# Storing the direct rows channel by channel, interleaved with the strips

## The chip, the cores and the metric

The kernel runs on one core of one Trainium2 chip. The metric is the device time of one execution in microseconds (us), the median over the runs of a kernel.

## The reference

The input `x` is 1 x 16 x 2048 x 2048 in f32 (268 MB). It is normalised in 8 groups of two channels, and a layer with 15 weight matrices over the 2-D index set is added to it. Cut to what matters:

```python
def _gn(v, G=8, eps=1e-5):            # mean and variance over two channels and all of H, W
    g = v.reshape(B_, G, C_ // G, H_, W_)
    return ((g - mean(g)) / jnp.sqrt(var(g) + eps)).reshape(v.shape)

# layer: for each of 15 partitions of {row in, col in, row out, col out} one 16 x 16 matrix W:
#   Y[o,i,j] += W^T X[c,i,j], W^T X[c,j,i], and terms of row sums, column sums, diagonal, total
x = x + layer(_gn(x), weights, bias)
```

So each output position (i, j) needs x[:, i, j] and x[:, j, i], one 32-to-16 product over channels, and vectors that come from row sums, column sums and the diagonal.

## The kernel before

**Two passes.** The first 620 us read x once in tiles of 128 rows for the statistics. Some 80 us of small work on the vectors follow. The second pass reads x again and writes the output.

**Blocks.** The second pass walks over blocks of 256 x 256 positions (`B`): first 28 blocks off the diagonal (`PAIR_BLOCKS`), where a block (r, s) also produces the block (s, r), then 8 on the diagonal (`DIAG_BLOCKS`). A pair block needs 4 MB of x at (r, s), loaded as *direct rows* into partitions 0 to 63 of `mixed_in`, and 4 MB at (s, r), loaded as *strips* into partitions 64 to 127 of `turned`, which VectorE transposes in 32 x 32 pieces into `mixed_in` (`turn`, L680). TensorE mixes both with one 128 x 128 matrix and adds the vectors (`mix_block`, L584 and L590); its output has the turned result in partitions 0 to 63 and the direct result in partitions 64 to 127.

**Units and pieces.** A block is 8 units (`UNITS`) of 8 x 4 rows; two units are a piece, so there are 4 pieces (`PIECES`) to a block. Partition `c * 4 + q` of a half holds channel c and the rows whose number is q modulo 4 (`Q` = 4), 16 rows of 256 columns of them in a piece. `result` has two slots of one piece each, and `kk % 2` picks the slot.

**Who does what.** SyncE issues the strip loads, a whole block ahead (`load_strips`, L324). ScalarE issues the direct loads (`load_rows`, L285): those for the piece after next go out once TensorE has mixed the second unit of a piece, between the evictions of its first and its second unit. ScalarE also evicts PSUM into `result` (`evacuate_block`, L497) and counts `evacuated` up. Before the first unit of a piece it waits until the slot of `result` has been stored (`direct_stored[slot]`). VectorE transposes the lower half of `result` back into `turned` (`turn_back`, L779), counting `taken` up; ahead of a block's unit 0 it waits until the strips of the block before last have been stored out of the same half of the double buffer (`turned_stored[par]`). Behind each turn-back it turns the unit four ahead. GpSimd issues all stores of the pair blocks (`block_stores`): the direct rows of this block (L281) and the strips of the block before (L359). In the diagonal blocks ScalarE issues the direct stores, and the change leaves those as they are.

**Order of the stores before.** Per piece GpSimd issues four strip transfers of the block before, waits for the eviction of this piece, and issues four transfers of direct rows. A transfer of direct rows takes one `q`: 16 partitions (one of each channel), 16 rows, 1 KB a row, 256 KB. A strip transfer takes one channel: 32 partitions x 8 x 1 KB, 256 KB. GpSimd's transfers go through one DMA queue, in order. In x and the output a channel is 16 MB and a row 8 KB.

Of the kernel before, what the change touches and what calls it, by code (L numbers as in the profile page):

```python
# [14 lines left out]
C = 16  # L15
# [18 lines left out]
Q = 4  # L34
H = C * Q
LOWER, UPPER = 0, H
B = 256
NB = N // B
M_BLOCK = B // Q
M_UNIT = 8  # L40
UNIT = M_UNIT * B
UNITS = M_BLOCK // M_UNIT
PIECE = 2 * UNIT
PIECES = UNITS // 2
# [4 lines left out]
PAIR_BLOCKS = BLOCKS - DIAG_BLOCKS  # L49
ROWS_PIECE = 2 * M_UNIT * Q  # L50
FREE = 2
LEAD = 4
PIECE_DMAS = Q * 16
ALL_DIAGONAL = DIAG_BLOCKS * PIECES // 2 * PIECE_DMAS
ALL_DIRECT = PAIR_BLOCKS * PIECES // 2 * PIECE_DMAS
STRIP_DMAS = SB * 2 * 16
DIAG_STRIP_DMAS = (SB - ROWS_PIECE // 32) * 2 * 16

# [48 lines left out]
def program(nc, x, weights, bias, consts, out):  # L107
    with ExitStack() as ctx:
        def sb(name, shape, dt=F32):
            return ctx.enter_context(nc.sbuf_tensor(name, shape, dt))  # L110

        def sem(name):
            return ctx.enter_context(nc.semaphore(name))
# [4 lines left out]
        result = sb("result", [P, 2 * PIECE + B])  # L118
# [83 lines left out]
        direct_stored = [sem(f"direct_stored{k}") for k in range(2)]  # L202
        diagonal_stored = [sem(f"diagonal_stored{k}") for k in range(2)]
# [4 lines left out]
        out_m = out.rearrange("c (m q) s -> c m q s", q=Q)  # L208
# [18 lines left out]
        def direct_dram(t, at_block, kk, rr, diag):  # L227
            r, s = at_block
            c0 = first_col(diag, kk)
            return t[:, bass.ds(r * M_BLOCK + kk * 2 * M_UNIT, 2 * M_UNIT), rr, bass.ds(s * B + c0, B - c0)]  # L230

        def piece_side(t, base, kk, rr, diag):
            slot = kk % 2
            v = t[base + rr:base + H:Q, slot * PIECE:(slot + 1) * PIECE].rearrange("p (m s) -> p m s", s=B)
            return v[:, :, first_col(diag, kk):]

        def strip_width(diag, b, own):

            return (b * 32 // ROWS_PIECE + own) * ROWS_PIECE if diag else B
# [9 lines left out]
        def channel_dram(t, at_block, c):  # L249
            r, s = at_block  # L250
            return t[c, bass.ds(s * B, B), bass.ds(r * B, B)].rearrange("(b s) r -> s b r", s=32)

        def channel_side(base, par, c):
            lo = base + 32 * (c // C8)
            return turned[lo:lo + 32, par, :].rearrange("p (b c r) -> p b c r", b=SB, c=C8)[:, :, c % C8, :]
# [13 lines left out]
        def unit_cols(k):  # L269

            return ((k // 2) % 2) * PIECE + (k % 2) * UNIT

        def wait_if(eng, semaphore, value):

            if not isinstance(value, int) or value > 0:
                eng.wait_ge(semaphore, value)

        def store_piece(eng, at_block, kk, diag):
            stored = diagonal_stored if diag else direct_stored
            for rr in range(Q):  # L280
                eng.dma_start(direct_dram(out_m, at_block, kk, rr, diag),  # L281
                              piece_side(result, UPPER, kk, rr, diag)).then_inc(stored[kk % 2], 16)
# [71 lines left out]

        @block.gpsimd
        def _(pool):
            def store_channels(at_block, par, cs):
                for c in cs:
                    pool.dma_start(channel_dram(out, at_block, c), channel_side(LOWER, par, c)).then_inc(turned_stored[par], 16)  # L359

            def store_strips(at_block, par, bs, diag):
                for b in bs:
                    w = strip_width(diag, b, 0)
                    if w == 0:
                        continue
                    for h in range(2):
                        pool.dma_start(turned_dram(out, at_block, b, h, w), strip_side(LOWER, par, b, h, w)).then_inc(turned_stored[par], 16)  # L367

            def diagonal_block_stores(p, par):
                here = place(pool, p, True)  # L370
                pool.wait_ge(taken, p * UNITS + (UNITS - 2 + FREE))
                store_strips(here, par, range(SB), True)

            def block_stores(p, par, first=False):

                here = place(pool, p, False)
                if not first:
                    behind = place(pool, p - 1, False)
                    pool.wait_ge(taken, p * UNITS + FREE)
                for kk in range(PIECES):  # L380
                    if not first:
                        store_channels(behind, 1 - par, range(4 * kk, 4 * kk + 4))
                    pool.wait_ge(evacuated, p * UNITS + (2 * kk + 2 + FREE))
                    store_piece(pool, here, kk, False)

            block_stores(0, 0, first=True)
            with pool.Fori(0, PAIR_BLOCKS // 2 - 1) as i:
                block_stores(i * 2 + 1, 1)
                block_stores(i * 2 + 2, 0)
            block_stores(PAIR_BLOCKS - 1, 1)  # L390
            pool.wait_ge(taken, PAIR_BLOCKS * UNITS + FREE)
            store_channels(block_of(PAIR_BLOCKS - 1, False), 1, range(C))
            with pool.Fori(PAIR_BLOCKS // 2, BLOCKS // 2) as i:
                diagonal_block_stores(i * 2, 0)
                diagonal_block_stores(i * 2 + 1, 1)
            for slot in range(2):
                pool.wait_ge(diagonal_stored[slot], ALL_DIAGONAL)
                pool.wait_ge(direct_stored[slot], ALL_DIRECT)
                pool.wait_ge(turned_stored[slot], PAIR_BLOCKS // 2 * STRIP_DMAS + DIAG_BLOCKS // 2 * DIAG_STRIP_DMAS)
# [3 lines left out]
        def _(act):  # L403
# [62 lines left out]
            def evacuate_block(p, par, diag=False, next_diag=False, last=False):  # L466
                first_diag = isinstance(p, int) and p == PAIR_BLOCKS
                here = place(act, p, diag)
                following = None if last else place(act, p + 1, next_diag)
                act.wait_ge(bias_ready, p * 2 + 2)  # L470
                for k in range(UNITS):
                    act.wait_ge(mixed, p * UNITS + (k + 1))
                    if k % 2 == 1 and (k < 4 or not last):
                        for rr in range(Q):
                            if k < 4:
                                load_rows(act, here, k // 2 + 2, rr, diag)
                            else:
                                load_rows(act, following, k // 2 - 2, rr, next_diag)
                    if k == 1 and isinstance(p, int) and p < 2:
                        act.wait_ge(along_ready, 2 if p == 0 else 4)  # L480
                    if k == 1 and not last:
                        act.wait_ge(evacuated, p * UNITS + FREE)
                        bias_slices(p + 1, 1 - par, next_diag)
                    if k % 2 == 0:

                        slot, before = (k // 2) % 2, p * (2 * PIECE_DMAS) + (k // 4) * PIECE_DMAS
                        if not diag:
                            wait_if(act, direct_stored[slot], before)
                        elif first_diag and k < 4:
                            act.wait_ge(direct_stored[slot], ALL_DIRECT)  # L490
                        else:
                            act.wait_ge(diagonal_stored[slot], before - ALL_DIRECT)
                        wait_if(act, taken, p * UNITS + k)
                    banks = psum[:, 4 * (k % 2):4 * (k % 2) + 4, :].rearrange("p b (m s) -> p (b m) s", s=B)
                    for m in range(M_UNIT):
                        lo, c0 = unit_cols(k) + m * B, first_col(diag, k // 2)
                        one = nc.scalar.activation(result[:, lo + c0:lo + B], banks[:, m, c0:], ACT.Identity,  # L497
                                                   bias=per_row_now[:, par, k * M_UNIT + m:k * M_UNIT + m + 1])
                    one.then_inc(evacuated, 1)
                    if diag and k % 2 == 0:  # L500
                        if k > 0:
                            store_diagonal_piece(p, k // 2 - 1)
                        elif not first_diag:
                            store_diagonal_piece(p - 1, PIECES - 1)
# [17 lines left out]
        def _(pe):  # L522
# [50 lines left out]
            def mix_block(p, par, diag=False):  # L573
                for k in range(UNITS):
                    if k % 2 == 0:
                        pe.wait_ge(direct_loaded[(k // 2) % 2], p * (2 * PIECE_DMAS) + (k // 4 + 1) * PIECE_DMAS)
                    pe.wait_ge(turned_ready, p * UNITS + (k + 1))
# [267 lines left out]
```

## Time and profile before

| | |
|---|---|
| median of 3 runs | 3536.71 us (3533.06 to 3551.18) |
| the profiled execution's own time | 3530.16 us |
| its span | 3528.5 us |
| TensorE / VectorE / ScalarE / GpSimd busy | 55% / 48% / 36% / 16% of the span |
| moved by DMA | 815.22 MB, mean 231 GB/s |
| HBM read / written | 545.59 MB / 268.44 MB |

The span runs from the first instruction to the end of the last within the profiled execution; its own time is 1.7 us longer. Engine shares are averages over both passes. DMA shares are means over the core's 16 DMA engines, and a share near 1 says that they nearly always had a packet under way, not that they moved bytes at their best rate: the rate stands beside the share.

### The profile page before, as it was taken

The numbers are of one execution on the slowest core, as the hardware profiler recorded it, in microseconds if no ns is written. First come the engines' busy times: TensorE is split into PE (matmuls) and PEld (weight loads), VectorE is DVE, ScalarE is ACT, GpSimd is POOL, SyncE is SP. The second block draws the span as 40 slices with busy tenths as digits, with TensorE's granted clock in tenths as the row PEclk, the third lists the DMA queues.
The fourth block names the chain that finished last, engine by engine and source line by source line (L and its number), as shares of the span: only waits on it lengthen the run. The fifth ranks groups of instructions, "written<-read, shape, count | busy, mean of one in ns | idle before, by whom it ended". The sixth has DMA issues, their size and how long they took to land.

```text
span 3528.5 us, 26778 instructions
## 1 busy us (share of the span) xinstructions
PE 1951.2 (55%) x5594; PEld 715.9 (20%) x5594; DVE 1706.0 (48%) x2150; ACT 1254.9 (36%) x2840; POOL 572.1 (16%) x996
## 2 busy tenths in 40 slices
PE   6667666755455555455555654555455554444543
PEld 0000000222122222222222221222122221222222
DVE  7777777544344444434444444444444443332332
ACT  5666566433232333322323323333222322222322
POOL 0000000012222222212222222222122222011001
PEclk7666666677677777777777777777777777666776
DMA  9999999799989999999999999999999999778787
GB/s 406 421 421 422 421 421 421 202 187 203 188 220 200 197 223 214 209 193 207 204 185 215 214 199 211 214 225 225 188 200 200 210 211 177 136 142 145 130 133 100
DMA packets 462584, 815.22 MB, mean 231 GB/s; under 512 B 66062, under 2 KB 369166, under 8 KB 429710
## 3 DMA queue, kind: packets, MB, share of 16 engines
q0 software_dynamic: 76288, 247.53, 35.2%
q1 hardware_dynamic: 195856, 409.30, 34.3%
q10 hardware_dynamic: 190334, 157.36, 23.3%
q14 instruction: 86, 0.70, 0.1%
q8 instruction: 20, 0.33, 0.0%
HBM read 545.59 MB, written 268.44 MB: 231 GB/s over the span
## 4 chain that ended last, share of the span: by engine, by line
DMA 57%; PE 19%; ACT 9%; ACTq 7%; issue 6%; DVE 0%; SPq 0%; POOLq 0%; POOL 0%; DVEq 0%
DMA mixed_in<-in_x 39%; PE psum L584 15%; DMA turned<-in_x 11%; DMA out<-result 8%; ACTq L285 6%; ACT mixed_in L427 5%; ACT result L497 4%; PE psum L590 3%; ACTq L281 2%; ACT mixed_in L422 0%; PE psum L567 0%; PE psum L565 0%; ACT result L424 0%; PE psum L561 0%; SPq L294 0%
## 5 line engine op out<-in xcount | busy, mean ns | idle before, releaser
L584 PE MATMUL psum<-mixed_in,mix 128*128 128x512 f32 (+3 forms) x2304 | 1275.1, 710 | 1318.2 <-DMA mixed_in<-in_x 1031.4
L497 ACT ACTIVATE result<-psum,per_row_now 128x256 f32<-128x256 f32 (+3 forms) x2304 | 830.2, 471 | 1824.3 <-PE psum L590 972.6
L779 DVE STREAM_TRANSPOSE turned<-result 64x2048 f32<-64x2048 f32 x224 | 516.0, 2303 | 1160.5 <-ACT result L497 1153.4
L584 PEld LDWEIGHTS psum<-mixed_in,mix 128*128 128x128 f32 x2304 | 542.4, 248 | 1938.8 <-issue 1721.3
L680 DVE STREAM_TRANSPOSE mixed_in<-turned 64x2048 f32<-64x2048 f32 (+3 forms) x288 | 613.2, 2130 | 69.6 <-DMA turned<-in_x 61.4
L281 POOL DMA_DIRECT2D out<-result x448 | 253.5, 566 | 2380.6 <-ACT result L497 2357.6
L530 PE MATMUL psum<-turned,result 128*32 128x512 f32 x2048 | 428.7, 926 | 213.4 <-DMA turned<-in_x 213.4
L634 DVE BATCH_NORM_STATS2 result<-turned 128x6 f32<-128x512 f32 x640 | 394.7, 679 | 0.0
L590 PE MATMUL psum<-along_now,spread 96*128 96x512 bf16 (+3 forms) x1152 | 281.1, 368 | 0.0
L359 POOL DMA_DIRECT2D out<-turned x448 | 262.3, 586 | 70.1 <-issue 50.7
L422 ACT ACTIVATE mixed_in<-turned 128x2048 bf16<-128x2048 f32 x96 | 183.4, 1910 | 230.4 <-DMA turned<-in_x 230.3
L427 ACT ACTIVATE mixed_in<-turned,result 128x2048 bf16<-128x2048 f32 x96 | 191.1, 1992 | 1.0
L530 PEld LDWEIGHTS psum<-turned,result 128*32 128x32 f32 x2048 | 48.3, 130 | 593.6 <-DMA turned<-in_x 591.7
L789 DVE STREAM_TRANSPOSE turned<-result 64x1536 f32<-64x1536 f32 (+2 forms) x48 | 59.4, 1237 | 222.2 <-ACT result L497 222.0
L590 PEld LDWEIGHTS psum<-along_now,spread 96*128 96x128 bf16 x1152 | 115.0, 101 | 212.8 <-issue 147.7
L630 DVE SCALAR_TENSOR_TENSOR result<-turned,result 128x128 f32<-128x128 f32 x256 | 72.0, 281 | 156.2 <-DMA turned<-in_x 155.8
L367 POOL DMA_DIRECT2D out<-turned x96 | 56.1, 585 | 482.6 <-DVE result L772 414.8
L765 DVE TENSOR_TENSOR diag_add<-on_diag,mask 64x32 f32<-64x32 f32 x64 | 12.1, 189 | 158.5 <-ACT result L497 157.9
L454 ACT COPY per_row_now<-per_row 128x64 f32 (+1 forms) x36 | 8.8, 244 | 163.9 <-issue 142.2
L640 DVE BATCH_NORM_AGGREGATE result<-result 128x2 f32<-128x24 f32 x160 | 23.8, 216 | 0.0
L630 DVE DVE_READ_ACCUMULATOR result<-turned,result 128x1 f32 x256 | 21.1, 82 | 0.0
L427 ACT ACTIVATION_READ_ACCUMULATOR mixed_in<-turned,result 128x1 f32 x96 | 17.9, 187 | 0.0
(96 smaller groups left out, 150.6 us busy)
## 6 DMA issues: line engine op xcount, KB each, us to landing
turned<-in_x SPq DMA_DIRECT2D x256, 1024.0 KB, 14.3
turned<-in_x SPq DMA_DIRECT2D x480, 256.0 KB, 23.4
mixed_in<-in_x ACTq DMA_DIRECT2D x472, 256.0 KB, 15.5
out<-result POOLq DMA_DIRECT2D x448, 256.0 KB, 14.2
out<-turned POOLq DMA_DIRECT2D x448, 256.0 KB, 16.6
out<-result ACTq DMA_DIRECT2D x32, 256.0 KB, 9.8
turned<-in_x SPq DMA_DIRECT2D x32, 192.0 KB, 11.9
mixed_in<-in_x ACTq DMA_DIRECT2D x32, 192.0 KB, 17.2
```

The source lines that it names most:

```text
L281: eng.dma_start(direct_dram(out_m, at_block, kk, rr, diag), piece_side(result, UPPER, kk, rr, diag)).then_inc(stored[kk % 2], 16)
L285: eng.dma_start(piece_side(mixed_flat, LOWER, kk, rr, diag), direct_dram(x_m, at_block, kk, rr, diag)).then_inc(direct_loaded[kk % 2], 16)
L359: pool.dma_start(channel_dram(out, at_block, c), channel_side(LOWER, par, c)).then_inc(turned_stored[par], 16)
L422: nc.scalar.activation(act_junk[:, n, :], tiles[:, k, :], ACT.Identity, accum_out=act_sums[:, 0, n:n + 1]).then_inc(sums_made, 1)
L427: nc.scalar.activation(act_junk[:, N_ACT + n, :], tiles[:, k, :], ACT.Square, bias=act_means[:, n:n + 1], scale=-1.0, accum_out=act_sums[: ...
L497: one = nc.scalar.activation(result[:, lo + c0:lo + B], banks[:, m, c0:], ACT.Identity, bias=per_row_now[:, par, k * M_UNIT + m:k * M_UNIT ...
L530: one = nc.tensor.matmul(psum[32 * j:32 * j + 32, 4, :], const["pick"][:, c:c + 32], tiles[:, g % RING1, j * BANK:(j + 1) * BANK], start=F ...
L584: nc.tensor.matmul(banks[j], mix[:, :], mixed_flat[:, lo:lo + BANK].rearrange("p (m s) -> p m s", s=B)[:, :, c0:], start=True, stop=False, ...
L590: one = nc.tensor.matmul(banks[j], spread[0:VP, :], along_now[:, par, c0:].unsqueeze(1).to_broadcast([VP, units_m, B - c0]), start=False, ...
L634: one = v.bn_stats(chunk_stats[:, k, j, :], tiles[:, k, j * BANK:(j + 1) * BANK])
L680: v.transpose(unit_side(mixed_flat, UPPER, k, c0).rearrange("p m (b s) -> p m b s", s=32), unit_strips(UPPER, par, k, c0 // 32)).then_inc( ...
L779: return v.transpose(unit_strips(LOWER, par, k, 0), unit_side(result, LOWER, k, 0).rearrange("p m (b s) -> p m b s", s=32))
```

## The change

GpSimd no longer stores the direct rows of a piece in 4 transfers, one for each `q` over all channels, but in 16, one for each channel over all four `q`: 4 partitions, 16 rows in each, 1 KB a row, 64 KB. The strips of the block before keep their form, but one strip transfer now follows each four channel transfers, and all of them stand behind the wait for the piece's eviction. The counts that others wait for follow (`PIECE_STORES`, 16 transfers a piece).

```diff
-ALL_DIRECT = PAIR_BLOCKS * PIECES // 2 * PIECE_DMAS
+PIECE_STORES = C * 16
+ALL_DIRECT = PAIR_BLOCKS * PIECES // 2 * PIECE_STORES
...
+            def store_row_channels(at_block, kk, cs):
+                r, s = at_block
+                for c in cs:
+                    rows = out_m[c, bass.ds(r * M_BLOCK + kk * 2 * M_UNIT, 2 * M_UNIT), :, bass.ds(s * B, B)]
+                    slot = result[UPPER + c * Q:UPPER + (c + 1) * Q, (kk % 2) * PIECE:(kk % 2 + 1) * PIECE]
+                    pool.dma_start(rows.rearrange("m q s -> q m s"), slot.rearrange("p (m s) -> p m s", s=B)).then_inc(direct_stored[kk % 2], 16)
...
                 for kk in range(PIECES):
-                    if not first:
-                        store_channels(behind, 1 - par, range(4 * kk, 4 * kk + 4))
                     pool.wait_ge(evacuated, p * UNITS + (2 * kk + 2 + FREE))
-                    store_piece(pool, here, kk, False)
+                    for n in range(4):
+                        store_row_channels(here, kk, range(4 * n, 4 * n + 4))
+                        if not first:
+                            store_channels(behind, 1 - par, [4 * kk + n])
...
-                            wait_if(act, direct_stored[slot], before)
+                            wait_if(act, direct_stored[slot], pieces * PIECE_STORES)
```

On GpSimd, the last pair block (written out behind the loop), first two pieces, before the change; `result` holds the direct rows, `turned` the strips, and the shapes are partitions x rows x columns:

```order
L359 DMA out<-turned 32x8x256 [waits taken]
L359 DMA out<-turned 32x8x256 x3
L281 DMA out<-result 16x16x256 [waits evacuated]
L281 DMA out<-result 16x16x256 x3
L359 DMA out<-turned 32x8x256 x4
```

The same place after the change:

```order
L363 DMA out<-result 4x16x256 [waits evacuated,taken]
L363 DMA out<-result 4x16x256 x3
L367 DMA out<-turned 32x8x256
L363 DMA out<-result 4x16x256 x4
L367 DMA out<-turned 32x8x256
```

The first strips of the block before no longer go ahead of the wait for the eviction, and each of them has four small transfers ahead of it.

On GpSimd, the end of the same block, before:

```order
L281 DMA out<-result 16x16x256 [waits evacuated]
L281 DMA out<-result 16x16x256 x3
L359 DMA out<-turned 32x8x256 x4
L281 DMA out<-result 16x16x256 [waits evacuated]
L281 DMA out<-result 16x16x256 x3
L359 DMA out<-turned 32x8x256 [waits taken]
```

And after:

```order
L363 DMA out<-result 4x16x256 [waits evacuated]
L363 DMA out<-result 4x16x256 x3
L367 DMA out<-turned 32x8x256
L363 DMA out<-result 4x16x256 x4
L367 DMA out<-turned 32x8x256
L363 DMA out<-result 4x16x256 x4
L367 DMA out<-turned 32x8x256
L363 DMA out<-result 4x16x256 x4
L367 DMA out<-turned 32x8x256
L367 DMA out<-turned 32x8x256 [waits taken]
```

The last four strips of the block before (behind the third piece's direct rows in the first listing) are now issued only after this block's last eviction, each behind four transfers of direct rows; the last transfer of direct rows has 18 others ahead of it instead of 3.

## Rows read from the trace of the kernel before

**Rows 1.** The page: span, and DMA busy tenths in 40 slices.
```profile
span 3528.5 us, 26778 instructions
DMA  9999999799989999999999999999999999778787
```

**Rows 2.** The page's chain that ended last, shares of the span.
```profile
DMA 57%; PE 19%; ACT 9%; ACTq 7%; issue 6%; DVE 0%; SPq 0%; POOLq 0%; POOL 0%; DVEq 0%
DMA mixed_in<-in_x 39%; PE psum L584 15%; DMA turned<-in_x 11%; DMA out<-result 8%; ACTq L285 6%; ACT mixed_in L427 5%; ACT result L497 4%; PE psum L590 3%; ACTq L281 2%; ACT mixed_in L422 0%; PE psum L567 0%; PE psum L565 0%; ACT result L424 0%; PE psum L561 0%; SPq L294 0%
```

**Rows 3.** Windows by stage; the last two columns are DMA share and GB/s.
```profile
0.00:620.00 620.00, 413.22 (x1972) 46.66 (x1976) 462.54 (x1352) 376.54 (x422) 0.20 (x4) 0.67 1.01 419
...
700.00:3010.00 2310.00, 1247.43 (x2731) 517.36 (x2729) 1040.79 (x460) 698.21 (x1870) 515.74 (x896) 0.75 0.94 205
3010.00:3528.50 518.50, 233.07 (x708) 134.24 (x708) 158.92 (x224) 145.90 (x500) 56.12 (x96) 0.67 0.79 130
```

**Rows 4.** Waits over the span: total us, times, longest us.
```profile
POOL out L281 <- ACT result L497: 2357.6, 111, 708.0
...
PE psum L584 <- DMA mixed_in<-in_x: 1031.4, 103, 32.2
...
ACT result L497 <- DMA out<-result: 81.4, 17, 10.1
...
DVE turned L779 <- DMA out<-turned: 6.6, 1, 6.6
```

**Rows 5.** Line L281: duration ns min/median/max, first and last start; landing.
```profile
L281 POOL DMA_DIRECT2D out<-result x448: 563/566/679, 708.6 to 2957.1; - x150
...
DMA to landing us min/median/max: 2.5/13.2/32.8
```

**Rows 6.** The page's DMA issues: KB each, median us from issue to landing.
```profile
out<-result POOLq DMA_DIRECT2D x448, 256.0 KB, 14.2
out<-turned POOLq DMA_DIRECT2D x448, 256.0 KB, 16.6
```

**Rows 7.** Windows in one pair block, cut where GpSimd's queue passes between kinds.
```profile
1500.70:1515.10 14.40, 10.01 (x24) 3.98 (x22) 0.77 (x1) 1.94 (x5) 2.19 (x4) 0.86 0.89 168
1515.10:1525.40 10.30, 2.35 (x3) 1.18 (x4) 6.45 (x3) 4.66 (x13) 1.09 (x2) 0.50 0.91 197
1531.90:1542.40 10.50, 2.51 (x8) 0.77 (x6) 6.38 (x3) 4.31 (x12) 1.03 (x2) 0.81 1.01 178
1542.40:1548.70 6.30, 1.66 (x2) 0.84 (x3) 2.84 (x2) 0.00 (x0) 3.57 (x7) 0.50 1.01 237
1548.70:1557.40 8.70, 8.70 (x20) 3.62 (x19) 0.12 (x1) 3.03 (x8) 0.00 (x0) 0.81 0.97 201
1557.40:1567.70 10.30, 0.95 (x5) 0.21 (x3) 4.30 (x2) 3.03 (x8) 1.71 (x4) 0.74 0.94 251
1567.70:1579.40 11.70, 9.65 (x18) 4.15 (x19) 4.80 (x3) 2.01 (x6) 2.89 (x5) 0.65 1.08 179
1579.40:1588.00 8.60, 2.25 (x8) 0.70 (x6) 4.73 (x3) 4.04 (x11) 0.00 (x0) 0.89 0.92 227
```

**Rows 8.** Timeline of GpSimd at a block's last piece: start us, us.
```profile
1588.58 2.35 POOL L281 DMA_DIRECT2D out<-result  x4 [16.92 <-ACT result L497]
1592.26 2.51 POOL L359 DMA_DIRECT2D out<-turned  x4 [1.32 <-issue]
```

**Rows 9.** Timeline of ScalarE there: a block's unit 7, the next block's unit 2.
```profile
1584.82 3.03 ACT L497 ACTIVATE result<-psum,per_row_now 128x256 f32<-128x256 f32 x8 [4.41 <-issue]
...
1613.03 3.03 ACT L497 ACTIVATE result<-psum,per_row_now 128x256 f32<-128x256 f32 x8 [6.41 <-PE psum L590]
```

**Rows 10.** Timeline of VectorE there, the next block's first turn-back.
```profile
1598.88 2.30 DVE L779 STREAM_TRANSPOSE turned<-result 64x2048 f32<-64x2048 f32 x1 [6.35 <-ACT result L497]
```

**Rows 11.** Timeline of TensorE there, the next block's unit 4.
```profile
1628.95 6.15 PE L584 MATMUL psum<-mixed_in,mix 128*128 128x512 f32 x8 [11.66 <-DMA mixed_in<-in_x]
```

**Rows 12.** The page's groups: the diagonal strips' stores, 64 to 192 KB each.
```profile
L367 POOL DMA_DIRECT2D out<-turned x96 | 56.1, 585 | 482.6 <-DVE result L772 414.8
```

More of the change, by code:

```diff
@@ L484, in evacuate_block @@
                     if k % 2 == 0:
-                        slot, before = (k // 2) % 2, p * (2 * PIECE_DMAS) + (k // 4) * PIECE_DMAS
+                        slot, pieces = (k // 2) % 2, p * 2 + k // 4
                         if not diag:
-                            wait_if(act, direct_stored[slot], before)
+                            wait_if(act, direct_stored[slot], pieces * PIECE_STORES)
                         elif first_diag and k < 4:
@@ L491, in evacuate_block @@
                         else:
-                            act.wait_ge(diagonal_stored[slot], before - ALL_DIRECT)
+                            act.wait_ge(diagonal_stored[slot], (pieces - PAIR_BLOCKS * PIECES // 2) * PIECE_DMAS)
                         wait_if(act, taken, p * UNITS + k)
```

## The prediction

> **What bounds the kernel now.** I read the page first: DMA is busy at 9 tenths in nearly every slice of a span of 3528.5 us [rows 1], and the chain of work that ended last is 57% DMA, 39% of it direct loads into `mixed_in`; stores of direct rows are 8% [rows 2]. Windows by stage then show that a full DMA share is not a full rate. The first pass moves 419 GB/s at a share of 1.01; the pair stage, 2310 us and the only one that the change touches, moves 205 GB/s at a share of 0.94 [rows 3]. So a byte there holds a DMA engine about twice as long (0.94/205 against 1.01/419). The list of waits says who pays: TensorE waits 1031.4 us for direct loads, ten us a piece, while ScalarE waits only 81.4 us for stored rows and VectorE 6.6 us, once, for stored strips; GpSimd mostly sits and waits for evictions, 2357.6 us [rows 4]. The first and the last store of direct rows start at 708.6 and 2957.1 us [rows 5]: 111 steps between 112 pieces, 20.3 us a piece, 81 us a block. The stage is bound by how fast the DMA engines drain loads and stores together; the loop through TensorE and ScalarE waits for them.
>
> **The form of the transfers.** What holds the engines so long can be read from windows that follow GpSimd's queue through one block. I cut them where the queue's packets pass from four transfers of direct rows to four of strips and back; the first, third, fifth and seventh window have the direct rows in flight, the others the strips, and the loads run in all [rows 7]. Direct rows: 14.4 us at 168 GB/s, 10.5 at 178, 8.7 at 201, 11.7 at 179, that is 8.13 MB in 45.3 us, 179.5 GB/s. Strips: 10.3 us at 197, 6.3 at 237, 10.3 at 251, 8.6 at 227, 8.06 MB in 35.5 us, 227 GB/s. The DMA share is 0.89 to 1.08 in both. So with the same number of bytes per transfer the direct rows are the ones that slow everything. A transfer of direct rows goes to 16 channels at once, 16 MB apart; a strip transfer stays in one channel. The new transfer stays in one channel too.
>
> The Trainium skill, "DMA: Bandwidth & Descriptors", section "Latency and other measured facts", says that copies whose partitions lie 4 MiB or more apart in HBM run at 103 GB/s where a pitch of 512 KiB gave 207. The windows agree in direction (179.5 against 227, with loads running beside), and by the page's ratio alone the direct rows' own time would halve, an estimate far above my sum.
>
> **Price of the form.** The direct rows' windows are 45.3 of some 91 us of this block, which is longer than the mean of 81, so I scale them to 40.3 us. If the new transfers let everything flow at the strips' rate, a block saves 40.3 x (1 - 179.5/227) = 8.4 us, and 28 blocks 236 us. If the form does nothing, 0. New transfers are unlike both: each stays in one channel, but four of them, 16 MB apart, can be in flight together, and only four partitions feed each. I take the middle, **-118 us**; the trace holds nothing nearer.
>
> **Price of more transfers.** A block gets 48 more of them. Issuing costs GpSimd 2.35 us for four of rows and 2.51 for four strips [rows 8], so a piece is 16 x 0.59 + 4 x 0.63 = 12 us of issuing instead of 5. An issue took 566 ns at 256 KB [rows 5] and 585 ns on average at 64 to 192 KB [rows 12], so I take no less for a small one. That lies under the wait for evictions, which stays 20.3 - 12 = 8 us a piece. With that cover gone (an issue above 20.3/20 = 1.0 us) each further 0.1 us would cost 2 us a piece. On the DMA engines the 12 added completions a piece are not to be seen apart in any row. Below they cost nothing; above, if each held every engine as long as 1 KB does in this stage (205/16 = 12.8 GB/s [rows 3], 0.08 us), 12 x 112 x 0.08 = 108 us. They carry no data, so I take **+10 us**, near the lower end.
>
> **Price of the order: the slot of `result`.** Before, the four transfers of direct rows go out within 2.35 us and land after 13.2 us in the median, 32.8 at the longest [rows 5]. Now the last one has 18 ahead of it, three of them strips of 256 KB, and is issued 11 us after the first. ScalarE needs the slot for the piece after next. At this block's end the eviction of unit 7 ends at 1587.9 and that of the next block's unit 2, the same slot, starts at 1613.0 [rows 9]; GpSimd starts at 1588.6 [rows 8]. Last issue at 1599.6 plus 13.2 is 1612.8, just in time; with the longest landing it is 1632.4, 19 us late. This place is tight: a mean piece has 2 x 20.3 us less the 11 us or so from its first to its last eviction, 29 us, so 5 us to spare. A late slot is not hidden: behind ScalarE's wait stand the eviction of the first unit and, right after it, the direct loads for the piece after next, for which TensorE waits already [rows 4]. The bounds are 0 and, with a wait like today's mean of 81.4/17 = 4.8 us in every piece, 538 us. If the waits come in one piece of 13, 4.8 us each, it is 9 x 4.8 = 43; I take **+40 us**, near the lower end, because the trace has 17 such waits today, and faster draining pulls the landings in.
>
> **Price of the order: the strips' buffer.** The last strips of a block were issued before its last eviction; now the very last is issued at about 1588.6 + 11.8 = 1600.4 and lands 16.6 us later [rows 6], at 1617.0. VectorE's first turn-back into the same half started at 1598.9 [rows 10]: 18 us late, in every block. Queued behind it on VectorE is the turn of unit 4, done then at 1617.0 + 4.6 = 1621.6, which TensorE needs at 1629.0 [rows 11]: 7 us are left, and VectorE, busy 1040.8 of 2310 us [rows 3], catches up in the next units. I take **0**; with this cover gone it costs what lands beyond 24 us, for a landing of 30 us about 6 us a block, 170 us in all.
>
> **Sum.** -118 + 10 + 40 + 0 = -68 us against the profiled execution's own 3530.2 us, 3462 us. The median of the runs shown is 6.5 us above that execution; I give **3465 us**, 2.0% faster than the median.
>
> **Rivals.**
> *Full relief.* The rows drain like strips and no slot is late: -236 + 10, about 3305 us; with half the waits above 3330. For it: nearly the whole difference between the windows goes with the kind of store. Against: four channels are still in flight at once. Chance 0.13.
>
> *One lane a channel.* Four neighbouring partitions feed a transfer, and share what one DMA engine draws at best, 419/16 = 26 GB/s by the first pass [rows 3]. Then 64 KB last 2.5 us, and with four channels side by side 16 of them last 10 us a piece, against the 40.3/4 = 10.1 us of direct rows now: nothing is won, and completions and a few late slots leave +10 + 20, about 3560, or about 3535 if the slots are in time. The Trainium skill, "SBUF — State Buffer", section "Door 1: The DMA port swizzle", says that four neighbouring partitions share a port and were measured at 27.6 GB/s; no row here shows a transfer of four partitions. Chance 0.20, of which half within 0.5%.
>
> *The slot is late (other side).* The relief of 118 us comes, but in half of the 112 pieces ScalarE waits 3.5 us for rows that now drain behind strips: 196 + 10 - 118 = +88 us, about 3620. It decides from a mean wait of 1 us a piece (108/112). For it: the 25 us above. Against: 29 us in the mean, and today's waits are few. Chance 0.17.
>
> *GpSimd or few engines.* A small transfer costs more than 1.0 us to issue, or all of them fall on the same four DMA engines, where 16 x 2.5 us = 40 us a piece would double the stage: from 3700 up to 5700 us. Nothing in the profile speaks for it; issues of all sizes cost the same. Chance 0.04.
>
> My forecast has the remaining 0.46, with its own range of 3400 to 3530.
>
> **How the numbers follow.** About 0.5% (18 us) is what a measurement of this kernel can tell from no change. Forecast: 0.38 faster, 0.08 within. Full relief: 0.13 faster. One lane: 0.03 faster, 0.10 within, 0.07 slower. Late slot: 0.17 slower. The last: 0.04 slower. Together 0.54 faster, 0.18 within, 0.28 slower. The range of 3350 to 3620 leaves out the better part of full relief and what lies above a late slot.
>
> **What would show it.** In the profile after, the stage's rate should rise from 205 to about 212 GB/s, its pieces shorten from 20.3 to 19.6 us, and TensorE's wait for direct loads fall. GpSimd should be busy some 1050 us in 1792 row transfers near 570 ns. ScalarE's wait for stored rows should grow to about 120 us, VectorE's for stored strips to hundreds of us without TensorE waiting for turned units. I am wrong if row transfers take longer to land than before and the rate falls (one lane), if ScalarE's wait for them passes 200 us (late slot), or if an issue lasts over 1 us.

## The result, and the profile after

The changed kernel takes 3355.6 us in the median of 10 runs (3351.24 to 3366.24), the kernel before 3535.77 (3516.03 to 3551.18): the ratio is 0.9495, 95% interval 0.9476 to 0.9515. That is 5% faster where 2% was forecast; the direction held, the size did not. The profiled execution has a span of 3355.4 us.

The page of the changed kernel, its span, queues (packets, MB, share of 16 engines) and the chain that ended last:

```profile
span 3355.4 us, 30619 instructions
...
DMA packets 570167, 817.20 MB, mean 244 GB/s; under 512 B 173582, under 2 KB 476686, under 8 KB 537230
...
q0 software_dynamic: 183808, 248.99, 31.4%
...
DMA 35%; issue 27%; ACT 14%; PE 12%; ACTq 6%; POOL 3%; POOLq 2%; DVE 0%; SPq 0%; DVEq 0%
DMA out<-result 14%; DMA turned<-in_x 11%; DMA mixed_in<-in_x 10%; PE psum L593 9%; ACT result L506 7%; ACT mixed_in L436 6%; ACTq L286 4%; POOL out L363 3%; PE psum L599 2%; ACTq L282 1%; POOLq L363 1%; POOL out L367 1%; DMA out<-turned 0%; ACT mixed_in L431 0%; ACTq L421 0%
```

The chain has turned over against [rows 2]: direct loads fell from 39% to 10% of the span, stores of direct rows rose from 8% to 14%, and 27% is "issue", for the most part stretches in which GpSimd is sending transfers out one by one. Windows by stage (DMA share and GB/s last):

```profile
0.00:620.00 620.00, 401.59 (x1976) 46.30 (x1976) 462.63 (x1352) 376.71 (x422) 0.20 (x4) 0.69 1.01 419
...
700.00:2840.00 2140.00, 1240.19 (x2745) 512.80 (x2743) 1043.03 (x464) 702.01 (x1886) 1384.41 (x2240) 0.78 0.97 222
2840.00:3355.40 515.40, 225.96 (x696) 130.71 (x696) 156.81 (x220) 142.00 (x487) 56.14 (x96) 0.65 0.78 129
```

Of the 173 us between the two spans, 170 are in the pair stage, 2140 us instead of the 2310 of [rows 3], at 222 GB/s instead of 205. The first pass and the diagonal stage stand as they were. The waits, with those that answer to [rows 4]:

```profile
POOL out L363 <- ACT result L506: 1111.1, 73, 708.6
...
DVE turned L788 <- DMA out<-turned: 769.7, 26, 44.5
ACT result L506 <- DMA out<-result: 627.3, 58, 28.4
...
PE psum L593 <- ACT result L506: 526.9, 106, 20.5
...
PE psum L593 <- DMA mixed_in<-in_x: 406.0, 45, 24.7
...
PE psum L593 <- DVE mixed_in L689: 224.8, 26, 12.4
```

The last line and the one for evictions (L506) had been, in the kernel before:

```profile
PE psum L584 <- ACT result L497: 238.7, 56, 15.5
...
PE psum L584 <- DVE mixed_in L680: 47.8, 4, 21.6
```

So TensorE waits 625 us less for direct loads (406.0 us, before 1031.4), but 288 us more for ScalarE's evictions and 177 us more for units that VectorE turns. What is left, 160 us, is its saving ahead of these matmuls, nearly the 173 us of the spans.

ScalarE's wait for stored rows rose from 81.4 to 627.3 and VectorE's for stored strips from 6.6 to 769.7. Line L363, which answers to [rows 5], and the issues that answer to [rows 6]:

```profile
L363 POOL DMA_DIRECT2D out<-result x1792: 622/624/766, 709.2 to 2797.2; - x200
...
DMA to landing us min/median/max: 3.5/9.8/34.4
```

```profile
L363 POOL DMA_DIRECT2D out<-result x1792 | 1117.5, 624 | 1376.7 <-ACT result L506 1111.1
...
out<-result POOLq DMA_DIRECT2D x1792, 64.0 KB, 9.8
out<-turned POOLq DMA_DIRECT2D x448, 256.0 KB, 11.7
```

A row transfer is issued in 624 ns, more than the 566 of a 256 KB one, and strips, whose form is unchanged but whose place in the queue is not, land after 11.7 us instead of 16.6. A piece now takes (2797.2 - 709.2)/1791 x 16 = 18.7 us instead of 20.3.

### The profile page after: what moved, and what is told of

Read it like the earlier page. It is cut to its first block, busy times and chain, and to the rows that moved or that the text cites. A ratio compares the mean times of both kernels' runs of the same rounds, so it can differ in the third digit from the quotient of the medians.

```text
span 3355.4 us, 30619 instructions
## 1 busy us (share of the span) xinstructions
PE 1926.0 (57%) x5594; PEld 708.0 (21%) x5594; DVE 1706.2 (51%) x2150; ACT 1254.1 (37%) x2840; POOL 1440.8 (43%) x2340
## 2 busy tenths in 40 slices
DMA packets 570167, 817.20 MB, mean 244 GB/s; under 512 B 173582, under 2 KB 476686, under 8 KB 537230
## 4 chain that ended last, share of the span: by engine, by line
DMA 35%; issue 27%; ACT 14%; PE 12%; ACTq 6%; POOL 3%; POOLq 2%; DVE 0%; SPq 0%; DVEq 0%
DMA out<-result 14%; DMA turned<-in_x 11%; DMA mixed_in<-in_x 10%; PE psum L593 9%; ACT result L506 7%; ACT mixed_in L436 6%; ACTq L286 4%; POOL out L363 3%; PE psum L599 2%; ACTq L282 1%; POOLq L363 1%; POOL out L367 1%; DMA out<-turned 0%; ACT mixed_in L431 0%; ACTq L421 0%
## 5 line engine op out<-in xcount | busy, mean ns | idle before, releaser
L593 PE MATMUL psum<-mixed_in,mix 128*128 128x512 f32 (+3 forms) x2304 | 1258.0, 702 | 1157.7 <-ACT result L506 526.9
L363 POOL DMA_DIRECT2D out<-result x1792 | 1117.5, 624 | 1376.7 <-ACT result L506 1111.1
L506 ACT ACTIVATE result<-psum,per_row_now 128x256 f32<-128x256 f32 (+3 forms) x2304 | 829.6, 471 | 1720.6 <-issue 1000.2
L788 DVE STREAM_TRANSPOSE turned<-result 64x2048 f32<-64x2048 f32 x224 | 516.0, 2303 | 1051.0 <-DMA out<-turned 769.7
L593 PEld LDWEIGHTS psum<-mixed_in,mix 128*128 128x128 f32 x2304 | 533.8, 245 | 1770.4 <-issue 1476.2
L539 PE MATMUL psum<-turned,result 128*32 128x512 f32 x2048 | 417.1, 902 | 224.3 <-DMA turned<-in_x 224.3
## 6 DMA issues: line engine op xcount, KB each, us to landing
out<-turned POOLq DMA_DIRECT2D x448, 256.0 KB, 11.7
```

What stands on the lines that cost most here:

```text
L363: pool.dma_start(rows.rearrange("m q s -> q m s"), slot.rearrange("p (m s) -> p m s", s=B)).then_inc(direct_stored[kk % 2], 16)
L539: one = nc.tensor.matmul(psum[32 * j:32 * j + 32, 4, :], const["pick"][:, c:c + 32], tiles[:, g % RING1, j * BANK:(j + 1) * BANK], start=F ...
L593: nc.tensor.matmul(banks[j], mix[:, :], mixed_flat[:, lo:lo + BANK].rearrange("p (m s) -> p m s", s=B)[:, :, c0:], start=True, stop=False, ...
L788: return v.transpose(unit_strips(LOWER, par, k, 0), unit_side(result, LOWER, k, 0).rearrange("p m (b s) -> p m b s", s=32))
```

## The experiments

Each is given by its ratio to the kernel before on the same chip in the same session, since that kernel's own median moved between sessions (3527 to 3571 us). The diffs of experiments 1, 3, 6, 7 and 11 are against the changed kernel, those of 2 and 5 against the kernel before; "old order" means four strips ahead of the wait and then the row transfers, as in experiment 1.

**1. The form without the order** (`e1_form_alone`): channel transfers, but strips ahead of the wait as before. Theory A is the prediction's: a transfer within one channel drains faster.

```diff
                 for kk in range(PIECES):
+                    if not first:
+                        store_channels(behind, 1 - par, range(4 * kk, 4 * kk + 4))
                     pool.wait_ge(evacuated, p * UNITS + (2 * kk + 2 + FREE))
-                    for n in range(4):
-                        store_row_channels(here, kk, range(4 * n, 4 * n + 4))
-                        if not first:
-                            store_channels(behind, 1 - par, [4 * kk + n])
+                    store_row_channels(here, kk, range(C))
```

> Channel transfers in the old order (four strips ahead of the wait, then 16 channel transfers). Theory A, the form lets rows drain faster and the new order costs by its late slots and strips: waits for stored rows and strips fall from 627 and 770 us to below 250 and 100, time 3230 to 3330 us. Theory B, the gain is the finer mixing of rows and strips: 3480 us or more. Theory C, form and order are worth little apart: 3355 within 1%.

Measured 3329.52 us, ratio 0.9415 (0.938 to 0.945). The form alone gives more than the whole change; with this form the new order takes back 0.8%. The waits did not fall as expected:

```profile
ACT result L505 <- DMA out<-result: 494.4, 57, 26.1
...
DVE turned L787 <- DMA out<-turned: 346.8, 26, 26.2
```

So most of ScalarE's wait for its slot came with the 16 transfers, in the old order too: 81.4 us before, 494.4 here, 627.3 with the new order.

**2. The order without the form** (`e2_order_alone`): 16-channel transfers, each followed by one strip, all behind the eviction.

```diff
-                    if not first:
-                        store_channels(behind, 1 - par, range(4 * kk, 4 * kk + 4))
                     pool.wait_ge(evacuated, p * UNITS + (2 * kk + 2 + FREE))
-                    store_piece(pool, here, kk, False)
+                    for rr in range(Q):
+                        pool.dma_start(direct_dram(out_m, here, kk, rr, False),
+                                       piece_side(result, UPPER, kk, rr, False)).then_inc(direct_stored[kk % 2], 16)
+                        if not first:
+                            store_channels(behind, 1 - par, [4 * kk + rr])
```

> Old transfers of 16 channels, all behind the eviction, one strip after each. Theory A: the rows still drain slowly and the late strips and slots are paid in full, 3560 to 3700 us. Theory B (mixing is what helps): 3350 to 3430 us.

Measured 3426.13 us, ratio 0.9685 (0.965 to 0.972). Theory A said slower. On the old form the order is worth 3% by itself. That it does so by mixing rows and strips is a reading: the order also spreads the four row transfers and puts every strip behind the eviction. The gains of form (5.85%) and order (3.15%) don't add up in the changed kernel, which has 5.05%.

**3. The same transfers cut across channels** (`e3_cut_across`). Number, size, partitions per transfer and order are those of the changed kernel, but each transfer takes four channels, 16 MB apart, at one `q`.

```diff
-                for c in cs:
-                    rows = out_m[c, bass.ds(r * M_BLOCK + kk * 2 * M_UNIT, 2 * M_UNIT), :, bass.ds(s * B, B)]
-                    slot = result[UPPER + c * Q:UPPER + (c + 1) * Q, (kk % 2) * PIECE:(kk % 2 + 1) * PIECE]
+                for t in cs:
+                    q, c = t // 4, t % 4 * 4
+                    rows = out_m[c:c + 4, bass.ds(r * M_BLOCK + kk * 2 * M_UNIT, 2 * M_UNIT), q, bass.ds(s * B, B)]
+                    slot = result[UPPER + c * Q + q:UPPER + (c + 4) * Q:Q, (kk % 2) * PIECE:(kk % 2 + 1) * PIECE]
...
```

> As the changed kernel in number, size and order of transfers (16 of 64 KB from 4 partitions), but each takes four channels, 16 MB apart, at one q, instead of one channel at four q. Theory A (addresses in one channel): no gain, 3500 to 3700 us. Theory D (small transfers land early and mix finely, whatever the addresses): 3340 to 3400 us.

Measured 3338.37 us, ratio 0.9445 (0.9407 to 0.9484), no slower than the changed kernel. Theory A falls for transfers of this size: the gain does not need one channel. The rival of one lane a channel, by which nothing is won with four neighbouring partitions, had already fallen with the changed kernel's 5%. This kernel changes addresses and partitions at once (four that lie 4 apart), so strictly only the two together make no difference.

**4. Part of the strips ahead** (`e4_strips_ahead`): two of a piece's four strips ahead of the wait, one after 8 row transfers, one after 16, otherwise as the changed kernel.

> Channel transfers, but of a piece's four strips two go ahead of the wait, one between the eighths, one behind. Theory A: between the form alone and the changed kernel, 3250 to 3340 us, with waits for strips below 300 us. If late strips cost nothing (the prediction's term of 0), no difference from the changed kernel beyond 0.5%.

Measured 3322.55 us, ratio 0.9374 (0.9335 to 0.9414), by ratios 1.3% faster than the changed kernel. The waits for strips, expected below 300 us, stayed at 769.4 us, and ScalarE's wait for its slot at 632.1 (both rows are under experiment 9), the same as in the changed kernel, so the time came from elsewhere.

**5. The burst spread in time** (`f1_paced`). Two theories were left. P: a megabyte of rows put into the queue within 2.4 us is what hurts, and 16 issues spread it. S: it hurts that all 16 DMA engines get rows at the same moment; a 4-partition transfer gives them to four at a time. This kernel is the one before with a GpSimd fill behind each row transfer.

```diff
+        spare = sb("spare", [P, 2048], BF16)
+        paused = sem("paused")
...
-                    store_piece(pool, here, kk, False)
+                    for rr in range(Q):
+                        pool.dma_start(direct_dram(out_m, here, kk, rr, False),
+                                       piece_side(result, UPPER, kk, rr, False)).then_inc(direct_stored[kk % 2], 16)
+                        nc.gpsimd.memset(spare[:, :], 0.0).then_inc(paused, 1)
+                        pool.wait_ge(paused, p * (PIECES * Q) + (kk * Q + rr + 1))
```

> The kernel before with one GpSimd fill of some 1 to 2 us behind each of the four row transfers of a piece (4 KB more of memory, nothing else): the same transfers in the same order, but the piece's 1 MB enters the queue over 7 to 10 us instead of 2.4. Theory P (the burst is what hurts, and 16 small issues spread it): 3330 to 3430 us. Theory S (a transfer on all 16 DMA engines at once hurts, four engines at a time don't): no change from before within 1%. Theory A has fallen already and expects no change either.

Measured 3454.34 us, ratio 0.9806 (0.975 to 0.9862). GpSimd's timeline of this kernel, and then of the form alone, one piece of each (start us, us):

```profile
1518.51 0.57 POOL L387 DMA_DIRECT2D out<-result  x1 [6.17 <-ACT result L503]
1519.06 1.82 POOL L389 MEMSET spare<- 128x2048 bf16 x1
1521.56 0.57 POOL L387 DMA_DIRECT2D out<-result  x1 [0.67 <-POOL spare L389]
...
1527.61 0.57 POOL L387 DMA_DIRECT2D out<-result  x1 [0.64 <-POOL spare L389]
```

```profile
1499.53 2.49 POOL L367 DMA_DIRECT2D out<-turned  x4 [0.21 <-issue]
1504.23 11.07 POOL L363 DMA_DIRECT2D out<-result  x16 [2.21 <-issue]
1515.30 2.48 POOL L367 DMA_DIRECT2D out<-turned  x4
```

A piece's rows go out over 9.7 us here (1518.5 to 1528.2) and over 11.1 us there, in the same order against the strips. One has 2%, the other 6%, so neither P's 3330 to 3430 us nor S's "no change" came out. Pace is part of it, not most.

**6. Half the engines, half the number** (`f2_eight_partitions`): old order, 8 row transfers a piece, 8 channels at one `q`, 128 KB.

```diff
...
-                for c in cs:
...
+                for t in cs:
+                    q, c = t // 2, t % 2 * 8
+                    rows = out_m[c:c + 8, bass.ds(r * M_BLOCK + kk * 2 * M_UNIT, 2 * M_UNIT), q, bass.ds(s * B, B)]
+                    slot = result[UPPER + c * Q + q:UPPER + (c + 8) * Q:Q, (kk % 2) * PIECE:(kk % 2 + 1) * PIECE]
...
```

> Old order, 8 row transfers a piece of 8 partitions (8 channels at one q), 128 KB each, so the 1 MB enters over some 5 us and each transfer runs on half of the engines. Both P and S expect a time between the kernel before (3541) and the form alone (3330): 3380 to 3470 us. If what counts is only that fewer than 16 engines share a transfer, it is already at 3330 to 3350.

Measured 3350.33 us, ratio 0.9497 (0.944 to 0.9554): already most of the gain, though the rows go out within 5.3 us, as its timeline has it:

```profile
1519.61 5.32 POOL L364 DMA_DIRECT2D out<-result  x8 [18.22 <-ACT result L506]
```

**7. Sixteen small transfers on all engines** (`f4_sixteen_narrow`): old order, 16 transfers of 64 KB as in the form alone, but from 16 partitions and 4 rows.

```diff
...
-                for c in cs:
...
+                for t in cs:
+                    q, m = t // 4, t % 4 * 4
+                    rows = out_m[:, bass.ds(r * M_BLOCK + kk * 2 * M_UNIT + m, 4), q, bass.ds(s * B, B)]
+                    slot = result[UPPER + q:P:Q, (kk % 2) * PIECE + m * B:(kk % 2) * PIECE + (m + 4) * B]
...
```

> Old order, 16 row transfers of 64 KB a piece as in the form alone, so the same number, size and pace of issue, but each from 16 partitions and 4 rows, so on all 16 DMA engines at once and over all 16 channels. Theory P: 3290 to 3350 us, no worse than the form alone. Theory S: 3480 to 3560 us.

Measured 3386.36 us, ratio 0.9617 (0.9557 to 0.9678), between the two: same number and size, pace 9.5 instead of 11.1 us, yet 2% slower than the form alone, and slower than experiment 6, which has half as many transfers and issues them in little more than half the time. Small pieces and pace give nearly 4%. The rest goes with transfers of fewer partitions, and a transfer of fewer partitions here is two things: it holds fewer engines, and it touches fewer channels at once (16, 8 or 4, and 1 in the form alone). No run puts rows on all 16 engines and into few channels, so the last 2% may be due to either.

That 4-partition transfers do run on four engines is read from the small packets. The kernel before, and then this one, count

```profile
DMA packets 462584, 815.22 MB, mean 231 GB/s; under 512 B 66062, under 2 KB 369166, under 8 KB 429710
...
DMA packets 484151, 815.82 MB, mean 241 GB/s; under 512 B 87566, under 2 KB 390670, under 8 KB 451214
```

The 21504 more under 512 B are 1344 more transfers x 16 completions (each transfer counts its semaphore up by 16). The changed kernel, with as many transfers, has 173582, another 86016 = 1792 x 48, four tiny packets for each of 12 engines that have no data. Since the DMA share, a mean over 16, is 0.97, the four with data must take turns.

**8. Cut across in the old order** (`g1_cut_across_old_order`): experiment 3's transfers in experiment 1's order.

> The form of e3 (four channels at one q, 4 partitions, 64 KB) in the old order, to stand beside the form alone. Theory S (few DMA engines at a time, whatever the addresses): ratio to before 0.935 to 0.948, as the form alone had 0.9415. Theory A' (addresses in one channel count once the order is the old one): 0.96 or more.

Measured 3342.32 us, ratio 0.9409 (0.9372 to 0.9445), as the form alone. With four partitions to a transfer, addresses don't matter in this order either.

**9. No strips left for the last piece** (`g3_strips_early`): experiment 4 with the 16 strips dealt out 6, 5, 5 and 0.

> As e4, but the 16 strips of the block before go out 6, 5, 5 and 0 to a piece, so none is left for the last piece. VectorE's wait for stored strips should fall from 769 us to below 100 us. If those waits cost time, the ratio falls from e4's 0.9374 to 0.92 or 0.93; if they are covered, as the prediction's term of 0 has it, it stays within 0.5%.

Measured 3351.67 us, ratio 0.9416 (0.9382 to 0.945). First the waits of experiment 4, then of this kernel:

```profile
DVE turned L792 <- DMA out<-turned: 769.4, 26, 43.9
ACT result L510 <- DMA out<-result: 632.1, 58, 27.0
...
PE psum L597 <- ACT result L510: 478.4, 102, 20.7
...
PE psum L597 <- DMA mixed_in<-in_x: 426.5, 51, 25.0
...
PE psum L597 <- DVE mixed_in L693: 221.7, 27, 12.0
```

```profile
DVE turned L790 <- ACT result L508: 1040.4, 175, 23.4
PE psum L595 <- ACT result L508: 564.0, 116, 16.9
PE psum L595 <- DMA mixed_in<-in_x: 553.3, 70, 29.4
ACT result L508 <- DMA out<-result: 552.0, 60, 25.3
...
PE psum L595 <- DVE mixed_in L691: 33.3, 4, 12.5
```

VectorE's 769.4 us of waiting for stored strips are gone from the list, and the time is no better. But they had not been hidden from TensorE: its wait for turned units falls with them, from 221.7 to 33.3 us, and its waits for direct loads and evictions rise by 127 and 86 us in their place. The strips are dealt out otherwise too, so this run shows that taking the wait away wins nothing, not that nothing else changed.

**10. The strips in small transfers too** (`g2_strips_cut_too`): experiment 6 with each strip transfer cut into four of 8 partitions.

> Like f2 (8 row transfers of 8 partitions, old order), and the strips too in transfers of 8 partitions, 64 KB, four for each one before. Theory S says that strips gain by the same means as rows: ratio to before 0.925 to 0.945 against f2's 0.9497. If only the rows' burst on 16 channels was the trouble, it stays at 0.9497 or rises, since the strips drained well before.

Measured 3348.82 us, ratio 0.9425 (0.9393 to 0.9456). Its interval touches that of experiment 6 (0.944 to 0.9554): a small gain at most, not settled. Its chain is 41% "issue" with 24 transfers a piece to send out, so this kernel can't tell what the form of the strips is worth by itself. How many engines an uncut strip runs on can be read from the queue of the kernel before:

```profile
q0 software_dynamic: 76288, 247.53, 35.2%
```

These packets are accounted for by 60416 of 4 KB (together 247.5 MB) and by 992 transfers x 16 completions = 15872, with none left over. By the reckoning of experiment 7, the old rows and the strips both ran on all 16 engines.

**11. Eight transfers in the new order** (`h1_eight_new_order`): experiment 6's transfers, one strip behind each two, all behind the eviction.

```diff
-                    if not first:
-                        store_channels(behind, 1 - par, range(4 * kk, 4 * kk + 4))
                     pool.wait_ge(evacuated, p * UNITS + (2 * kk + 2 + FREE))
-                    store_row_channels(here, kk, range(8))
+                    for n in range(4):
+                        store_row_channels(here, kk, range(2 * n, 2 * n + 2))
+                        if not first:
+                            store_channels(behind, 1 - par, [4 * kk + n])
```

> The row transfers of f2 (8 a piece, 8 partitions, 128 KB) in the changed kernel's order, one strip behind each two. By what the runs so far show, spreading over engines and mixing with strips work toward the same end, and eight transfers are issued in 5 us instead of 11, so that slots of the result come free earlier: ratio to before 0.935 to 0.950, ScalarE's wait for stored rows below 250 us. If the wait for slots is what holds the changed kernel at 0.9495, this comes out at 0.935 or less; if fewer engines at a time is what counts, at 0.945 or more.

Measured 3318.39 us, ratio 0.9272 (0.9208 to 0.9337), the best of all and, by ratios, clear of the changed kernel's 0.9476 to 0.9515 (by the times alone, taken in other sessions, the two lie 1.1% apart). Its chain and waits:

```profile
DMA 54%; PE 18%; ACT 10%; issue 7%; ACTq 7%; SPq 1%; DVE 1%; POOL 1%; POOLq 0%; DVEq 0%
```

```profile
PE psum L594 <- DMA mixed_in<-in_x: 975.5, 115, 29.1
...
DVE turned L789 <- DMA out<-turned: 579.8, 26, 36.4
...
ACT result L507 <- DMA out<-result: 219.0, 26, 26.7
```

ScalarE's wait for its slot is a third of the changed kernel's 627.3, and "issue" is back at 7% from 27%. GpSimd sends a piece out in 8 us instead of over 13. So the order is worth 3% at 4 row transfers a piece (experiment 2 against the kernel before) and some 2.4% at 8 (11 against 6), and costs 0.8% at 16 (the change against 1; 0.4%, with touching intervals, for 3 against 8). I take it that what turns it is the length of GpSimd's issue, which puts off the last rows of a slot. For it: ScalarE's wait for its slot is 73 to 219 us in the kernels with 4 or 8 row transfers and uncut strips, in either order, 109 us in experiment 7, whose 16 are issued in 9.5 us, and 494 to 699 us where a piece has 16 that take 11 us, or the 24 transfers of experiment 10. Against it as the whole cause: experiment 4 has the changed kernel's waits and is 1.3% faster. No run changes the issue time alone, so this stays open.

## Why the prediction missed

**The bound** was right: the DMA engines in the pair stage, and 170 of the 173 us are there.

**The price of the form** is the step that failed, in reason and in size. It read the windows [rows 7] as a matter of addresses, 16 channels against one, and took half of the difference, -118 us. Experiments 3 and 8 keep 16 MB steps within each transfer and lose nothing against transfers in one channel. In its place stands how rows are handed to the engines: the form alone is worth 5.85%, 207 us, and that is net of its completions and of the 494.4 us of slot waits that come with it. Of that, cutting and pacing, still on all engines and over all 16 channels, gives 3.8% (experiment 7), pacing alone 1.9% (5), and transfers of 4 or 8 partitions the rest (1, 6). Whether that rest is due to fewer engines or to fewer than 16 channels at once is open, and so is what slows the windows with the old rows. The number of engines alone doesn't explain them, as the strips of the fast windows ran on 16 too (experiment 10), but into one channel each. The form that would part the two is a row transfer of 16 partitions that takes four channels. The Trainium skill, "DMA: Bandwidth & Descriptors", section "Latency and other measured facts", gives a lower rate for copies at a pitch of 4 and 8 MiB than at 512 KiB; that it holds for the 16 MB here was the prediction's own step. For transfers of four partitions the runs don't bear that step out (ratios 0.9445 and 0.9409 with the 16 MB steps, 0.9495 and 0.9415 without); for 16 partitions at once no run here can tell.

**More transfers.** An issue took 624 ns, not 566, and a piece 13 us, not 12. GpSimd still stood idle ahead of row transfers, 1376.7 us by the page and 668 us without the first one, or 6 us a piece where 8 were to stay. But the issuing did not stay covered: it is most of the 27% "issue" of the chain. The +10 us for completions was never measured apart.

**The slot of `result`**, +40 us, was booked under the order, but most of the wait belongs to the 16 transfers: 494.4 us in the old order (experiment 1) and 118.4 in the new order with the old transfers (2). I expected waits of about 120 us, with more than 200 as the sign of a late slot; there were 627.3, so the sign came and the loss did not. The whole order costs 0.8%, 28 us, by the change against experiment 1. That this is near 40 is luck: it holds the gain by mixing and the late strips too, and experiment 4 has the same slot waits and is 1.3% faster. By the two lists of waits they stand largely where TensorE waited for direct loads before; that is my reading, since no run takes the slot waits away alone.

**What the order gives** is missing from the sum. I priced it only as a cost; in the new order the old transfers gain 3.15% (experiment 2).

**The strips' buffer**, 0: the runs bear out the price, not the picture. VectorE waited 769.7 us, and a kernel without that wait was no faster (experiment 9). But TensorE was to be spared, and its wait for turned units rose from 47.8 to 224.8 us; it took the place of other waits.

**Sum.** -118 + 10 + 40 gave -68 us. (3462 and 6.5 make 3468.5, where 3465 was given; nothing hangs on it.) The profiled executions' spans are 173 us apart. With the form at -207 and the order at +28 it is -179 against the medians' 180; they agree because the order's price is itself the change less the form, so this is no second proof.

**The rivals.** Full relief was nearest in time (3305) for the wrong reason. One lane a channel did not appear, and the late slot came as a wait but not as a loss. The stage's rate rose to 222 GB/s where 212 was forecast, and a piece fell to 18.7 us where 19.6 was. The range of 3350 to 3620 held the time at its edge.

## What to carry to other kernels

When a slow stretch differs from a fast one in addresses and also in the form of its transfers, price both and say which run would part them; change one of the two in it, not both. Where stores and loads share saturated DMA engines, try smaller transfers of fewer partitions and mix kinds in the queue, before touching the layout. Measure form and order together: in the new order 8 transfers of 128 KB (0.9272) beat both 4 of 256 (0.9685) and 16 of 64 (0.9495), while in the old order 16 (0.9415) were at least as good as 8 (0.9497). When "issue" appears in the chain, try fewer transfers, but it is no limit by itself: the form alone had 19% of it, against 6% in experiment 6. And a wait that an experiment takes away can come back as another; look at the sum of what the bounding engine waits for.

## What the runs showed of the hardware

A store from GpSimd out of 4 partitions with 16 rows each puts 48 small packets into the queue beside its data and 16 completions, one out of 8 partitions 32 (the kernel of experiment 6 has 101902 packets under 512 B: 66062 + 448 x 16 + 896 x 32), and a strip out of 8 partitions with 8 rows each 16 (experiment 10: 152078 packets under 512 B = 101902 - 448 x 16 + 1792 x 32). They are of 16 bytes: 1.38 MB more in the changed kernel than in experiment 7, for 86016 packets. GpSimd's issue took 624 ns for 4 partitions and 16 rows, 598 for 8 and 16, 566 for 16 and 16, but 514 for 16 partitions and 4 rows, so at 16 rows fewer partitions cost more issue time, and fewer rows cost less. Strips of unchanged form landed after 11.7 us instead of 16.6 in the form alone and in the changed kernel, but after 10.5 also with old rows that were only paced (experiment 5): so it does not take rows on fewer engines to bring that about.
